# Softmax-attention layer: text query and key projections issued one group per step between the image units, weighed into one bank

**Trace summary.** One profiled execution on the slowest core, in us unless ns is written; L12 is line 12 of the kernel. 1 busy time (PEld: TensorE's weight loads), 2 busy tenths in 40 slices (PEclk: granted clock), 3 DMA queues, 4 the chain that ended last, 5 costly groups with the idle time before them and its releaser, 6 DMA issues.

```text
span 655.9 us, 14725 instructions
## 1 busy us (share of the span) xinstructions
PE 548.0 (84%) x5758; PEld 449.7 (69%) x5759; DVE 222.5 (34%) x575; ACT 168.9 (26%) x433; POOL 162.0 (25%) x240
## 2 busy tenths in 40 slices
PE   4899898671069999729999999999989899999990
PEld 2547568561059999614677888887634789999990
DVE  2570101767001222071234343242353334333323
ACT  3236550120023333203411111212211123333230
POOL 6241210122743333320031110111037012222221
PEclk9979997855559999959955555555679999999996
DMA  7999231010211212194000000000302011111105
GB/s 267 312 273 235 116 137 61 1 73 18 77 42 55 59 55 60 43 359 179 1 3 2 2 2 2 2 2 2 145 31 77 13 31 49 42 43 43 45 26 171
DMA packets 30529, 51.77 MB, mean 79 GB/s; under 512 B 4300, under 2 KB 25059, under 8 KB 29329
## 3 DMA queue, kind: packets, MB, share of 16 engines
q1 hardware_dynamic: 25873, 41.73, 20.5%
q0 software_dynamic: 4608, 9.35, 4.4%
HBM read 36.87 MB, written 14.21 MB: 78 GB/s over the span
## 4 chain that ended last, share of the span: by engine, by line
PE 75%; DVE 8%; issue 6%; DMA 5%; POOL 3%; ACT 2%; SPq 1%; DVEq 0%; POOLq 0%
PE PS L1487 10%; PE PS L1467 7%; PE PS L1472 7%; PE PS L1711 5%; PE PS L1477 4%; PE PS L1574 4%; DMA arena<-in_wt 3%; PE PS L1545 3%; PE PS L1278 3%; PE PS L1645 3%; PE PS L1452 2%; POOL Xs L466 2%; PE PS L1696 2%; PE PS L1303 2%; PE PS L1211 2%
## 5 line engine op out<-in xcount | busy, mean ns | idle before, releaser
L482 POOL DMA_INDIRECT Ys<-arena,dest x50 | 48.8, 976 | 145.2 <-ACT arena L656 144.3
L1487 PE MATMUL PS<-arena 128*128 x400 | 73.8, 328 | 0.0
L1041 DVE COPY arena<-arena 96x1024 f32 (+1 forms) x50 | 41.2, 825 | 83.3 <-PE PS L1467 78.6
L1487 PEld LDWEIGHTS PS<-arena 128*128 128x128 f32 x400 | 64.4, 192 | 0.4 <-issue 0.3
L649 ACT ACTIVATE arena<-PS 128x512 f32<-128x512 f32 x50 | 29.9, 597 | 105.1 <-PE PS L1477 65.2
L1467 PE MATMUL PS<-arena 96*128 96x128 f32 x400 | 52.4, 287 | 1.0 <-ACT arena L638 1.0
L1467 PEld LDWEIGHTS PS<-arena 96*128 96x128 f32 x400 | 51.1, 203 | 1.9 <-ACT arena L638 1.9
L1472 PE MATMUL PS<-arena 128*128 128x128 f32 x400 | 48.9, 275 | 1.8 <-ACT arena L642 1.8
L1472 PEld LDWEIGHTS PS<-arena 128*128 128x128 f32 x400 | 47.4, 192 | 2.4 <-ACT arena L642 2.3
L1452 PE MATMUL PS<-ident,arena 128*96 128x128 f32 (+1 forms) x100 | 21.3, 296 | 32.4 <-DMA arena<-Xs 30.7
L466 POOL DMA_INDIRECT Xs<-xnd,place x36 | 35.4, 983 | 46.1 <-DVE place L997 35.8
(11 more groups left out here) (223 smaller groups left out, 964.5 us busy)
## 6 DMA issues: line engine op xcount, KB each, us to landing
arena<-in_m_w SPq DMA_DIRECT2D x8, 1152.0 KB, 10.6
arena<-in_m_w SPq DMA_DIRECT2D x8, 896.0 KB, 10.0
arena<-Xs SPq DMA_DIRECT2D x50, 96.5 KB, 1.9
Xs<-blank SPq DMA_DIRECT2D x4, 1158.0 KB, 12.5
arena<-in_wt SPq DMA_DIRECT2D x4, 960.0 KB, 14.2
arena<-Ys SPq DMA_DIRECT2D x16, 192.0 KB, 3.6
arena<-in_xT SPq DMA_DIRECT2D x4, 512.0 KB, 13.3
wsh<-in_sh_w SPq DMA_DIRECT2D x1, 1408.0 KB, 14.2
```

The source lines that it names most:

```text
L482: pool.indirect_dma_start(out=Ys, out_offset=bass.IndirectOffsetOnAxis(ap=dest[:, j % 4:j % 4 + 1], axis=0), in_=ys[:, j % 2, :], in_offse ...
L1041: V.tensor_copy(ws[k][0:RW[k], z, :], arena[0:RW[k], bass.ds(e + (WBASE[k]), W1[k])]).then_inc(staged[k], 1)
L1487: last = mm(PS[:, 4 + z, 0:C], hact[:, z, 128 * it:128 * it + 128], w, start=(it == 0), stop=(it == HT - 1))
```

**Starting point.**

| | us |
|---|---|
| median of 3 runs | 655.41 (655.33 to 657.19) |
| profiled execution, its time | 657.6 |
| profiled execution, its span | 655.9 |
| PE busy in the span | 548.0 (84%) |
| PEld busy | 449.7 (69%) |
| DVE busy | 222.5 (34%) |
| ACT busy | 168.9 (26%) |
| POOL busy | 162.0 (25%) |

**Task.**

```python
def _L1_attn_ref(x, W_attn, W_proj):
    qkv = x @ W_attn
    q, k, v = jnp.split(qkv, 3, axis=-1)
    # each to (B, heads, T, 16)
    att = jnp.einsum('bhqd,bhkd->bhqk', q, k) * scale
    att = att * causal + (1.0 - causal) * MASK_VALUE
    att = jax.nn.softmax(att, axis=-1)
    y = jnp.einsum('bhqk,bhkd->bhqd', att, v)
    return y.transpose(0, 2, 1, 3).reshape(B, T, C) @ W_proj
...
h = h + _L1_attn_ref(_layernorm(h, axis=-1), L1_attn_W_attn, L1_attn_W_proj)
```

**Change tried.** The four projection groups of the image chunk stay where they were. The eight groups of the two text chunks go into steps 0, 1, 2, 3, 4, 6, 8 and 10 of the unit loop, one group each (QK1_AT), after the weighing of unit u-2 and before the scores of unit u+1. Their copies on ACT and DVE go into the same steps. Image units are weighed into bank 6 alone, and bank 7 is free for projections, turns and the new groups; from step 10 on (TWO_BANKS) both banks alternate as before. PE therefore waits for the division of unit u-1 before it weighs unit u, and DVE divides ahead of the row maximum in these steps. The first scores of texts 0 to 3 (unit 8) and of texts 4 to 7 (unit 16) wait for their chunk.

```diff
+        QK1_AT = {0: (1, 0, 0), 1: (1, 0, 1), 2: (1, 1, 0), 3: (1, 1, 1), 4: (2, 0, 0), 6: (2, 0, 1), 8: (2, 1, 0), 10: (2, 1, 1)}
+        TWO_BANKS = IMG_UNITS + 2
+        def weigh_bank(u):
+            return 6 if u < IMG_UNITS else 6 + u % 2
+        def spare_bank(s):
+            return 7 if s < TWO_BANKS else 6 + (s + 1) % 2
...
 ACT, in the unit loop
+                if u in QK1_AT and QK1_AT[u][1] == 0:
+                    c, _, h = QK1_AT[u]
+                    off, N, _ = CHUNK1[c]
+                    act.wait_ge(q1_ps, 4 * c + h + 1)
+                    for z in range(2):
+                        A(qm[:, z, h, off:off + N], PS[0:HC, spare_bank(u), 0:N], ACT.Copy, scale=qmask[:, z:z + 1]).then_inc(q1_act, 1)
...
 DVE, in the unit loop
+                if 2 <= u < TWO_BANKS:
+                    divide(u - 2)
+                if u in QK1_AT and QK1_AT[u][1] == 1:
+                    keys(QK1_AT[u][0], QK1_AT[u][2], spare_bank(u))
                 if u + 1 < AFTER_UNITS:
                     row_max(u + 1)
...
-                if 2 <= u < AFTER_UNITS + 2:
+                if TWO_BANKS <= u < AFTER_UNITS + 2:
                     divide(u - 2)
...
 PE
+            def query_key1(c, s, h, bank):
+                off, N, _ = CHUNK1[c]
+                for k in range(2):
+                    last = mm(PS[0:HC, bank, 0:N], wat[:, k, s * C + h * HC:s * C + (h + 1) * HC], xnT[:, k, off:off + N],
+                              start=(k == 0), stop=(k == 1))
+                last.then_inc(q1_ps, 1)
...
+                if c == 0:
+                    pe.wait_ge(tp_out, TP_XN2 + need)
+                    for s in range(2):
+                        for h in range(2):
+                            query_key1(0, s, h, 2 * s + h)
...
 PE, scores
+                if u in (IMG_UNITS, IMG_UNITS + B):
+                    c = 1 + (u - IMG_UNITS) // B
+                    pe.wait_ge(q1_act, 4 + 4 * c)
+                    pe.wait_ge(q1_dve, 2 + 2 * c)
...
 PE, weigh
-                if u >= 2:
-                    pe.wait_ge(att1, u - 1)
+                if u >= 1:
+                    pe.wait_ge(att1, u if u <= IMG_UNITS else u - 1)
...
 PE, in the unit loop, behind weigh(u - 2)
+                if 1 <= u <= TWO_BANKS:
+                    if u - 1 in PROJECT_AT:
+                        pe.wait_ge(h3, PROJECT_AT[u - 1] + 1)
+                    else:
+                        c, s, h = QK1_AT[u - 1]
+                        if s == 0:
+                            pe.wait_ge(q1_act, 4 * c + 2 * h + 2)
+                        else:
+                            pe.wait_ge(q1_dve, 2 * c + h + 1)
+                if u in QK1_AT:
+                    query_key1(*QK1_AT[u], spare_bank(u))
```

More of the change, by code:

```diff
@@ L691, in _ @@
                 done = need
[L692 to L696, removed]
+                if c == 0:
+                    for h in range(2):
+                        act.wait_ge(q1_ps, h + 1)
+                        for z in range(2):
+                            A(qm[:, z, h, 0:N], PS[0:HC, h, 0:N], ACT.Copy, scale=qmask[:, z:z + 1]).then_inc(q1_act, 1)
             act.wait_ge(v_ones1, 2)
@@ L728, in _ @@
                     turned_max(u)
+                if u in QK1_AT and QK1_AT[u][1] == 0:
+                    c, _, h = QK1_AT[u]
+                    off, N, _ = CHUNK1[c]
+                    act.wait_ge(q1_ps, 4 * c + h + 1)
+                    for z in range(2):
+                        A(qm[:, z, h, off:off + N], PS[0:HC, spare_bank(u), 0:N], ACT.Copy, scale=qmask[:, z:z + 1]).then_inc(q1_act, 1)
                 if u in TURN_AT:
-                    tp_evac(TP_ATT1 + TURNS.index(TURN_AT[u]), TURN_AT[u], xnT, 6 + (u + 1) % 2)
+                    tp_evac(TP_ATT1 + TURNS.index(TURN_AT[u]), TURN_AT[u], xnT, spare_bank(u))
                 if u < AFTER_UNITS:
@@ L1104, in _, with keys @@
             dve.wait_ge(ld_a1, 64)
[L1105 to L1111, removed]
+            def keys(c, h, bank):
+                dve.wait_ge(q1_ps, 4 * c + 2 + h + 1)
+                bs, ks = (slice(0, B), slice(0, NP_)) if c == 0 else (slice(4 * c - 4, 4 * c), slice(NP_, NK))
+                dst = kT1[:, h, :].rearrange("p (b n) -> p b n", b=B)[:, bs, ks]
+                V.tensor_copy(dst, PS[0:HC, bank, 0:CHUNK1[c][1]].rearrange("p (b n) -> p b n", n=ks.stop - ks.start)).then_inc(q1_dve, 1)
+            for h in range(2):
+                keys(0, h, 2 + h)
             def row_max(u):
@@ L1128, in divide @@
                     dve.wait_ge(att1, u - 1)
-                step(V.reciprocal(rec[:, u % 2, 0:N], PS[0:HC, 6 + u % 2, 128:128 + N]))
-                V.tensor_tensor(out=attT1[:, h, off:off + N], in0=PS[0:HC, 6 + u % 2, 0:N], in1=rec[:, u % 2, 0:N],
+                step(V.reciprocal(rec[:, u % 2, 0:N], PS[0:HC, weigh_bank(u), 128:128 + N]))
+                V.tensor_tensor(out=attT1[:, h, off:off + N], in0=PS[0:HC, weigh_bank(u), 0:N], in1=rec[:, u % 2, 0:N],
                                 op=ALU.mult).then_inc(att1, 1)
@@ L1149, in _ @@
                     dve.wait_ge(y1_ps, t + 1)
-                    V.tensor_tensor(out=H[0:P, t, :], in0=PS[0:P, 6 + (u + 1) % 2, 0:C], in1=H[0:P, t, :], op=ALU.add).then_inc(h3, 1)
-                if 2 <= u < AFTER_UNITS + 2:
+                    V.tensor_tensor(out=H[0:P, t, :], in0=PS[0:P, spare_bank(u), 0:C], in1=H[0:P, t, :], op=ALU.add).then_inc(h3, 1)
+                if TWO_BANKS <= u < AFTER_UNITS + 2:
                     divide(u - 2)
@@ L1528, in _ @@
             pe.wait_ge(ld_a1, 64)
-            n, done = 0, 0
-            for ci, (off, N, need) in enumerate(CHUNK1):
+            def query_key1(c, s, h, bank):
[4 more added lines that the diff above has]
+                last.then_inc(q1_ps, 1)
+            done = 0
+            for c, (_, _, need) in enumerate(CHUNK1):
                 for t in TILES[done:need]:
@@ L1621, in weigh @@
                 pe.wait_ge(p_mask, u + 1)
-                if u >= 2:
-                    pe.wait_ge(att1, u - 1)
-                if u + 1 in PROJECT_AT:
+                if u >= 1:
+                    pe.wait_ge(att1, u if u <= IMG_UNITS else u - 1)
+                if u > IMG_UNITS and u + 1 in QK1_AT:
+                    pe.wait_ge(q1_dve, 6)
+                if u > IMG_UNITS and u + 1 in PROJECT_AT:
                     pe.wait_ge(h3, PROJECT_AT[u + 1] + 1)
-                if u + 1 in TURN_AT:
+                if u > IMG_UNITS and u + 1 in TURN_AT:
                     pe.wait_ge(tp_out, TP_ATT1 + TURNS.index(TURN_AT[u + 1]) + 1)
@@ L1633, in weigh @@
                             for i in range(3):
-                                last = mm(PS[32 * i:32 * i + 32, 6 + u % 2, c0 + 64 * k:c0 + 64 * k + 64],
+                                last = mm(PS[32 * i:32 * i + 32, weigh_bank(u), c0 + 64 * k:c0 + 64 * k + 64],
                                           one_img if ones_ else vi[:, 2 * t + k, 3 * h + i, :],
@@ L1637, in weigh @@
                     else:
-                        o = PS[:, 6 + u % 2, c0:c0 + NS]
+                        o = PS[:, weigh_bank(u), c0:c0 + NS]
                         for i in range(3):
@@ L1664, in _ @@
                     pe.wait_ge(masks_set, 2)
-                    pe.wait_ge(q1_act, 12)
-                    pe.wait_ge(q1_dve, 6)
+                    pe.wait_ge(q1_act, 4)
+                    pe.wait_ge(q1_dve, 2)
                     causal(0)
@@ L1683, in _ @@
                     weigh(u - 2)
-                if u in TURN_AT or u in PROJECT_AT:
+                if u >= TWO_BANKS and (u in QK1_AT or u in PROJECT_AT or u in TURN_AT):
                     pe.wait_ge(att1, min(u - 2, AFTER_UNITS))
+                if 1 <= u <= TWO_BANKS:
[9 more added lines that the diff above has]
+                    query_key1(*QK1_AT[u], spare_bank(u))
                 if u in TURN_AT:
@@ L1689, in _ @@
                     pe.wait_ge(xn_ready[3], b + 1)
-                    turn(TP_ATT1 + TURNS.index(b), b, xn, ROWS[b], 6 + (u + 1) % 2)
+                    turn(TP_ATT1 + TURNS.index(b), b, xn, ROWS[b], spare_bank(u))
                 if u in PROJECT_AT:
@@ L1695, in _ @@
                     for c in range(2):
-                        last = mm(PS[0:P, 6 + (u + 1) % 2, 0:C], attT1[:, c, OFF[t]:OFF[t] + P], wproj1[:, c, :], start=(c == 0), stop=(c == 1))
+                        last = mm(PS[0:P, spare_bank(u), 0:C], attT1[:, c, OFF[t]:OFF[t] + P], wproj1[:, c, :], start=(c == 0), stop=(c == 1))
                     last.then_inc(y1_ps, 1)
```

**Predicted.** PE was taken to bound the stage before and after; -9.3 + 1.2 - 1.5 - 2 + 1 + 4.2 = -6.4 us from 655.4 us gave 649.0 us, range 645.0 to 660.0 us.

**Outcome.** The kernel now needs 8.0% less time.

The changed kernel takes 604.18 us (median of 4, 603.09 to 605.62) against 656.3 us (median of 4, 655.33 to 658.89): a ratio of 0.920, with a 95% interval of 0.917 to 0.924. That is 52 us less, where 6.4 us less than 655.4 had been forecast. All 24 units of the attention now run at the full clock of PE; before, all but the first one and a half ran at half of it.

What follows compares the result with a forecast made beforehand.

Steps and rivals of the forecast that it cites:

- PE bounds the stage: Whole stage, before and after the change: PE sets the time, so moved work stays on the path; no size of its own.
- taking the text groups out of the front: Ahead of the unit loop: removing two text chunks saves 8.8 us of matmuls and about one wait, 9.3 us.
- a step with a group: Unit loop, steps 2 to 4: about 3.3 us with their group, against 3.85 us before; 1.5 us saved in all.
- the groups in steps 0 and 1: First two unit steps: groups fill idle time, add 0.6 us each (1.2 in all) and hold the full clock.
- the clock falls once the groups thin out: Unit loop: step 5 saves 2 us, then the clock falls; step 6 adds 1 us, steps 8 and 10 2.1 each.
- 1.5 + 2 us of that kind: Unit loop, savings from the held full clock: 1.5 us over steps 2 to 4, 2 us in step 5.
- one bank costs nothing: Unit loop: new waits for one bank end behind weighing and division that have a whole step to finish; 0 us.
- The rival on the slow side: Unit loop: clock falls by step 2, six groups cost 2.1 us each; +4.5 us, 659.9 us; slower by over 0.3%: 0.32.

**Why the prediction was wrong.**

Main cause of the outcome: PE's granted clock stays at 2.4 GHz through the whole attention instead of falling to 1.2 GHz after one and a half units. The proof is the kernel before with only two pairs of wide matmuls added, 1.2 us each, one in each of the first two unit steps: 605.6 us against 656.9, all four executions with the clock held, in the profiled one at 1.00 to the end of the loop. The changed kernel itself without groups in the loop took 660.2 us in its one execution, with two of the eight there 604.1. What in those two steps makes the clock fall is not settled: with the same two pairs put ahead of the value projections instead, and the steps left thin, the clock fell in two executions of four (656.6 and 658.6 us) and held in two (601.1 us both).

- That PE bounds the stage and that the work moved stays on the path: right. That taking the text groups out of the front saves 9.3 us, 8.8 of matmuls and one wait: nearly, and closer by luck than by the sum. The loop starts 9.4 us earlier, but 0.8 of it was there before the work that moved; the change saves 8.6 us, and PE still waits 0.34, 0.29 and 0.52 us there for its turned rows.
- That a step with a group takes about 3.3 us at the full clock: right, 3.44 us.
- That the groups in steps 0 and 1 keep the clock from falling there: right, and this is the decisive event. That they do so by filling idle time is not shown: the changed kernel still waits 0.54 and 0.38 us in these steps.
- That the clock falls once the groups thin out, after step 5, so that the gain is 2 us there and small losses after: wrong, and this is the step that failed. The prediction took the fall in steps 0 and 1 to be what unit work does to the clock at any time. But those two steps are special: no unit is weighed in them, and PE waits 0.49 us ahead of the first and 0.64 us in the second, for the turned maxima. From step 2 on the units hold the clock with nothing added, as the kernel before with the two added pairs shows. Text steps then take 3.33 us in place of 5.55, and the loop 43.9 us less; the prediction had only the 9.3 us and some 1.5 + 2 us of that kind.
- What speaks for the failed step, and misleads: in the trace of before, PE is busy for 119.9 of the 120 us from 330 to 450 us at half clock and the clock does not come back. That shows that this work does not raise the clock; it does not show that it fails to hold it. The two differ: the same text units hold 1.00 in the changed kernel.
- That one bank costs nothing: nearly. Without a group in the step it costs 0.3 us (2.76 against 2.45 us), as PE then waits 0.35 us for a row maximum behind the division; under a group this wait is hidden.
- The interleaving, which the change is about, is worth little by itself. With two banks, all groups in front and wasted wide work in the first two steps, the kernel takes 605.6 us (ratio to before 0.923, interval 0.917 to 0.929), the changed kernel 604.2 (0.920, 0.917 to 0.924): not told apart. The groups save 8.6 us in front, but at the full clock a step has hardly an idle moment to give them: an image step with a group takes 3.44 us, without one 2.76 with the single bank and 2.45 with two.
- The rival on the slow side, 659.9 us if the clock falls as before, was a real branch: groups only in steps 2, 3, 4 and 6 gave 661.9 us in one execution, and 603.7 to 614.4 in three, where the clock held or came back.

The Trainium skill, page "TensorE: Matmul & The Clock Gate", section "HAM oscillation — how this bites in real kernels", lays the fall of the clock to idle time of PE between bursts of matmuls. The direction agrees in part: work put into the two steps with waits held the clock, though the first wait stayed. But that section's gaps are waits for a DMA of several microseconds; here no wait in the 25 us ahead of the fall is longer than 0.64 us, and the trace decides: the fall needs no longer one. Nor does a wait of this kind always bring it. In the last 4 us of the loop of the changed kernel (404 to 408 us) PE is busy for 2.61 us and waits 1.35 us in one piece, and the clock stays at 1.00.

**What to carry to other kernels.**

Where a stage of small matmuls runs at half clock, look at its first steps, not at its mean: a pipeline that fills up (first stages without their later halves, a wait for the first result of another engine) can lose the clock for the whole stage. Test it over several executions by a microsecond or two of throw-away wide matmuls in those steps; if the stage speeds up, put useful work there. And read a stage that is 100% busy at half clock as one that does not raise the clock, not as one that cannot hold it.

**What the runs showed of the hardware.**

Windows, before and then in the changed kernel:

```profile
330.00:380.00 50.00, 49.92 (x855) 39.78 (x852) 20.45 (x39) 7.29 (x23) 9.34 (x17) 0.50 0.01 2
380.00:400.00 20.00, 20.00 (x334) 16.92 (x335) 7.32 (x16) 3.69 (x12) 3.46 (x5) 0.50 0.01 2
```

```profile
330.00:380.00 50.00, 48.31 (x1240) 38.99 (x1240) 31.15 (x61) 13.56 (x41) 11.74 (x20) 1.00 0.01 3
380.00:400.00 20.00, 19.16 (x519) 16.08 (x519) 11.61 (x24) 6.04 (x19) 3.77 (x6) 1.00 0.01 3
```

- The clock had two lasting courses for the same work. From 330 to 450 us of the kernel before, unit steps at 0.50 with PE busy for 119.9 of 120 us did not raise it. In the changed kernel the same units, begun at 1.00, kept it to the end of the loop, 92 us, with PE 97 and 96% busy in the middle (48.31 of 50 us, then 19.16 of 20 us).
- Having fallen, it rose again inside the loop in one trace, that of the kernel with groups in steps 2, 3, 4 and 6 only, when 1.65 us of projection and 2.37 us of a wide group came within one and a half steps; the groups alone (2.37 us in about six) did not raise it in steps 2 to 4. In the kernel before it rose at 465.5 us, behind the loop, during matmuls of 96x512.
- One kernel can take either course: the kernel before with two wide pairs ahead of the value projections took 601.1 us in one execution and 658.6 in another. A median of few executions of such a kernel says little; the mean granted clock of each (0.904 and 0.801 here) says which course it was.
